# Degree sums and the check for negative weights on TensorE and ScalarE, and the first edge stage's residual split between ScalarE and VectorE

**Profile.** One profiled execution on the slowest core, in us unless ns is written; L12 is line 12 of the kernel. 1 busy time (PEld: TensorE's weight loads), 2 busy tenths in 40 slices (PEclk: granted clock), 3 DMA queues, 4 the chain that ended last, 5 costly groups with the idle time before them and its releaser, 6 DMA issues. The chain is left out here.

```text
span 1448.8 us, 22439 instructions
## 1 busy us (share of the span) xinstructions
PE 1167.5 (81%) x5132; PEld 578.5 (40%) x5132; DVE 1092.7 (75%) x2078; ACT 898.0 (62%) x1340; POOL 758.2 (52%) x796
## 2 busy tenths in 40 slices
PE   3556465999999999999997769997666777777776
PEld 2345453333333333333332447443542333333333
DVE  5799774788888888888885766233535999999997
ACT  2344456677777777777773457332656777767674
POOL 3477664688788878888875422366222221221220
PEclk9577777999999999999998979999797999999998
DMA  8311112455444444545551000000002333333332
GB/s 225 85 47 40 54 40 97 158 175 169 173 177 163 176 176 164 179 171 166 178 170 47 0 1 1 0 0 0 1 19 64 105 109 102 104 115 95 109 111 75
DMA packets 102642, 146.30 MB, mean 101 GB/s; under 512 B 18404, under 2 KB 57512, under 8 KB 102568
## 3 DMA queue, kind: packets, MB, share of 16 engines
q1 hardware_dynamic: 99592, 140.92, 30.2%
q10 hardware_dynamic: 2976, 4.59, 1.1%
HBM read 107.29 MB, written 38.17 MB: 100 GB/s over the span
## 5 line engine op out<-in xcount | busy, mean ns | idle before, releaser
L1543 PE MATMUL PS<-WORK,WT 128*128 128x512 f32 x448 | 220.9, 616 | 0.2 <-DVE WORK L952 0.2
L1725 PE MATMUL PS<-WORK 128*128 128x512 bf16 x576 | 144.0, 387 | 85.0 <-ACT PS L1389 82.8
L952 DVE SCALAR_TENSOR_TENSOR WORK<-PS,COLB,WORK 128x1024 f32<-128x1024 f32 x112 | 143.8, 1284 | 83.3 <-PE PS L1543 82.4
L1266 ACT ACTIVATE WORK<-PS,COLB 128x1024 f32<-128x1024 f32 x112 | 124.7, 1114 | 130.2 <-PE PS L1568 130.2
L687 POOL TENSOR_TENSOR WORK<-WORK 128x512 f32<-128x512 f32 x112 | 142.1, 1269 | 88.9 <-DVE WORK L952 88.9
L1125 DVE SCALAR_TENSOR_TENSOR WORK<-PS,WORK 128x1024 f32<-128x1024 f32 x112 | 136.9, 1223 | 35.0 <-PE PS L1725 23.6
L1226 ACT ACTIVATE WORK<-X,STAT 128x128 f32<-128x128 f32 (+1 forms) x256 | 105.5, 485 | 76.7 <-DVE STAT L881 75.8
L957 DVE TENSOR_TENSOR WORK<-PS,WORK 128x1024 f32<-128x1024 f32 x112 | 137.2, 1225 | 13.1 <-PE PS L1554 1.6
L1389 ACT COPY PS<-WORK 128x1024 f32<-128x1024 f32 x96 | 97.7, 1018 | 73.9 <-DVE WORK L1125 72.3
L766 POOL TENSOR_TENSOR WORK<-YR,WORK 128x1024 f32<-128x1024 bf16 (+1 forms) x16 | 34.1, 2130 | 208.7 <-ACT WORK L1399 208.7
L1554 PE MATMUL PS<-WORK 128*128 128x512 bf16 x576 | 141.5, 382 | 0.0
(11 more groups left out here) (221 smaller groups left out, 2323.2 us busy)
## 6 DMA issues: line engine op xcount, KB each, us to landing
WORK<-neighbour_squares SPq DMA_DIRECT2D x112, 512.0 KB, 3.8
one_hots<-WORK SPq DMA_DIRECT2D x112, 256.0 KB, 2.9
WORK<-one_hots SPq DMA_DIRECT2D x112, 256.0 KB, 2.6
WORK<-adj_dram SPq DMA_DIRECT2D x32, 256.0 KB, 3.0
WORK<-neighbour_parts SPq DMA_DIRECT2D x448, 3.0 KB
out_dram<-X SPq DMA_DIRECT2D x16, 256.0 KB, 2.8
late_maps<-WORK SPq DMA_DIRECT2D x16, 192.0 KB
WORK<-late_maps SPq DMA_DIRECT2D x32, 64.0 KB, 1.9
```

The source lines that it names most:

```text
L952: nc.vector.scalar_tensor_tensor(M[w], bank(3, 2), b2c, GS, ALU.add, ALU.mult).then_inc(s_l1["prod"], 1)
L1266: nc.scalar.activation(SP[w], bank(1, 2).rearrange("p (g e) -> p g e", g=2), ACT.Exp, bias=b1c)\
L1543: last = mm(bank(3 + g), WT[:, W2, :], SP[w][:, g, :], start=True, stop=True)
L1725: last = mm(bank(2 * u + g), g4(PARTS[v][:, w, 1, :], (q // 3) * 2 + g), OHB[u][:, g * GC:(g + 1) * GC], start=False, stop=True, skip_grou ...
```

**Old kernel.**

| what | value |
|---|---|
| median of 3 runs | 1445.9 us |
| the profiled execution's own time | 1450.57 us |
| its span in the trace | 1448.8 us |
| TensorE busy | 1167.5 us, 81% |
| VectorE busy | 1092.7 us, 75% |
| ScalarE busy | 898.0 us, 62% |
| GpSimd busy | 758.2 us, 52% |
| mean granted TensorE clock, of full speed | 0.923 |
| VectorE busy in 20 to 30 us and 30 to 40 us (preparation) | 9.86 and 9.00 us |
| VectorE busy in 90 to 100 us (edge stage) | 9.48 us |
| ScalarE busy in 90 to 100 us | 3.49 us |
| TensorE busy in 90 to 100 us | 5.36 us |

**Task.**

```python
h = relu(layernorm(x))
degree = sum(adj, axis=2)
d_norm = 1 / sqrt(degree + 1e-8)
support = einsum('bnm,bmd->bnd', d_norm[:, :, None] * adj * d_norm[:, None, :], h)
x = x + support @ W + b
```

**Change tried.** ScalarE writes relu(-adj) of each group in bf16 (BELOW). TensorE sums it over the rows into one bank, over all groups, and makes the row sums of `adj` by four matmuls per group against a column of ones. VectorE adds the epsilon for four groups at once from the bank, and takes one maximum of the summed negative parts. The two reductions of every group on VectorE are gone. In the edge stage ScalarE scales the product from its bank into a new buffer (XS), in four operations of 128x128, and VectorE adds the buffer XB to it in one operation of 128x512. The waits follow these moves. Two semaphores of later stages are shared under another name.

```diff
             def ranks(t):                                   # VectorE, preparation
-                r4 = t % 4
-                dve.wait_ge(s_adj[r4], (t - r4) * 4 + 16)
-                nc.vector.reduce_sum(DEG[:, bass.ds(t * GB, GB)], by4(ADJ[r4]), AX.X).then_inc(s_deg, 1)
-                nc.vector.tensor_reduce(MINA[:, bass.ds(t * GB, GB)], by4(ADJ[r4]), AX.X, ALU.min).then_inc(s_deg, 1)
-                if t % 4 == 3:
-                    part = DEG[:, (t - 3) * GB:(t + 1) * GB]
-                    dve.wait_ge(s_deg, t * 2 + 2)
-                    nc.vector.tensor_scalar(part, part, DEG_EPS, None, ALU.add).then_inc(s_prep, 1)
+                if t % 4 == 0 and t:
+                    degrees(t // 4 - 1)
+
+            def degrees(k):
+                cols = slice(k * 4 * GB, (k + 1) * 4 * GB)
+                dve.wait_ge(s_sum, (k + 1) * 4)
+                nc.vector.tensor_scalar(DEG[:, cols], bank(3 + k % 2 * 4)[:, cols], DEG_EPS, None, ALU.add).then_inc(s_prep, 1)
...
             prepared(ranks, lists)
+            degrees(G // 4 - 1)
+            nc.vector.reduce_max(CHK[:, 3:4], bank(2), AX.X).then_inc(s_prep, 1)
...
             def load_adj(t, u, r4):                         # SyncE
-                sp.wait_ge(s_deg, due(t * 2 - 6))
+                sp.wait_ge(s_deg, due(t - 3))
...
             def store(t):                                   # ScalarE, preparation
+                act.wait_ge(s_adj[t % 4], t // 4 * 16 + 16)
+                act.wait_ge(s_sum, due(t - 1))
+                nc.scalar.activation(BELOW[t % 2], ADJ[t % 4], ACT.Relu, scale=-1.0).then_inc(s_deg, 1)
                 store_at(t, t % 2)
...
+            def sums(t):                                    # TensorE, preparation
+                if active(t, G):
+                    pe.wait_ge(s_at, t + 1)
+                    pe.wait_ge(s_deg, t + 1)
+                    mm(bank(2), onesb[:, :], BELOW[t % 2], start=(t == 0), stop=True, skip_group_check=True)
+                    if t % 4 == 0 and t > 4:
+                        pe.wait_ge(s_prep, t // 4 - 1)
+                    for q in range(GB):
+                        last = mm(bank(3 + t // 4 % 2 * 4)[:, t * GB + q:t * GB + q + 1], AT[:, t * GC + q * N:t * GC + (q + 1) * N],
+                                  ones[:, 0:1], start=True, stop=True, skip_group_check=True)
+                    last.then_inc(s_sum, 1)
+
+            def transposed(t):
+                ranks(t, t % 2, t % 4)
+                sums(t - 1)
+            prepared(transposed, lists)
+            sums(G - 1)
             pe.wait_ge(s_w, 16 * LOADS)
-            pe.wait_ge(s_at, G)
+            pe.wait_ge(s_prep, 5)
...
             def layer0(t, u):                               # VectorE, edge stage
                 h = t - 3
                 if active(h, G):
-                    dve.wait_ge(s_p2[2], due(h + 1))
+                    dve.wait_ge(s_p2[5], due(h + 1))
                     dve.wait_ge(s_p2[4], due(h + 1))
-                    for q in range(GB):
-                        last = nc.vector.scalar_tensor_tensor(
-                            X[:, bass.ds(h * GC + q * D, D)], bank(2 + (1 - u))[:, q * D:(q + 1) * D],
-                            DEG[:, bass.ds(h * GB + q, 1)], XB[1 - u][:, q * D:(q + 1) * D],
-                            ALU.mult, ALU.add)
-                    last.then_inc(s_p2[3], 1)
+                    nc.vector.tensor_tensor(X[:, gsl(h)], XS[1 - u], XB[1 - u], ALU.add).then_inc(s_p2[3], 1)
...
             def layer0(t, u):                               # ScalarE, edge stage, at the end of the step
+                e = t - 3
+                if active(e, G):
+                    act.wait_ge(s_p2[2], due(e + 1))
+                    act.wait_ge(s_p2[3], due(e - 1))
+                    for q in range(GB):
+                        last = nc.scalar.activation(XS[1 - u][:, q * D:(q + 1) * D], bank(2 + (1 - u))[:, q * D:(q + 1) * D],
+                                                    ACT.Copy, scale=DEG[:, bass.ds(e * GB + q, 1)])
+                    last.then_inc(s_p2[5], 1)
-            with_lists(layer0, 2, lists, EARLY, FIRST1)
+            with_lists(layer0, 3, lists, EARLY, FIRST1)
...
-                    pe.wait_ge(s_p2[3], due(e - 1))         # TensorE, edge stage, before W0
+                    pe.wait_ge(s_p2[5], due(e - 1))
...
-            nc.vector.tensor_reduce(CHK[:, 3:4], MINA[:, :], AX.X, ALU.min).then_inc(s_chk, 1)
```

**Estimate beforehand.** The prediction took a chain from VectorE through ScalarE and back to bound each edge stage step. From 1445.9 us it added 15 for the edge stage and took off 2, giving 1459 us, range 1447 to 1471 us.

**After the run.** Run time went up by 2.4%.

The changed kernel takes 1480.6 us (median of 4 runs, 1477.92 to 1482.43) against 1445.8 us before (4 runs, 1444.23 to 1449.53): 34.8 us more, a ratio of 1.0235 with a 95% interval of 1.0209 to 1.0261. I had forecast 1459 us and a range that ends at 1471 us.

The account below looks back on a forecast made before the run.

Parts of the forecast that it names:

- The closed chain in the edge stage: First edge stage: VectorE's add waits for ScalarE's scaling, behind normalising and copy that VectorE releases in the same step; 15 us lost.
- Its size: Edge stage loss: seven steps with lists at 1.6 us, six without at 0.5, about 1 us at the end, 15 us.
- The step without lists: Edge stage step without list work: from 4.06 us to about 4.6 us, 0.5 more.
- the four scalings: ScalarE's scalings in each edge stage step: between 1.06 and 1.65 us, taken as 1.35 us together.
- normalising and copy together: ScalarE's work ahead of the scalings in an edge stage step: about 1.65 + 0.55 us.
- The step with lists: Edge stage step with list work: from 8.15 to about 9.75 us, 1.6 more, by an unfilled idle stretch before the add.
- The term that was mis-sized: VectorE's one 128x512 add per edge stage step, replacing four operations of 1.12 us together: estimated at 0.65 us.
- The preparation: the step that failed: Preparation: reductions leave VectorE, some 9.5 us where it was the limit; with TensorE's added matmuls only 1 to 2 us gained.
- the other side: Preparation gives back 9.5 us, scalings take 0.27 us each, edge stage loses only 6 us: about 1442 us; faster 0.09.

**Why the prediction was wrong.**

**The main cause.** The change made both of its stretches longer: 12.2 us in the preparation, because TensorE became its limit, and 19.8 us in the edge stage, because VectorE's residual add was tied to ScalarE work that VectorE itself releases late in the same step. The kernel with only the preparation changed took 1457.9 us and the one with only the edge stage changed 1466.6 us, against 1444.4 us before; the two losses of 13.5 and 22.2 us make up the 34.8 us measured. The direction was forecast, the size was not: 13 us expected. In the forecast nearly all of it came from the edge stage, and the preparation stood on the side of the gains.

**The closed chain in the edge stage: right in kind.** The forecast was that the add must wait for normalising, copy and scaling behind VectorE's own release. The trace shows VectorE idle for 1.64 us before each add in the steady steps. With the scaling moved ahead of the normalising, and not a microsecond of work less, the stage fell from 123.5 to 107.9 us (103.7 before). So the place of the scaling, not its amount, cost 15.6 us; 4.2 us of the loss stay with it in the better place.

**Its size: 15 us forecast, 19.8 measured.** The step without lists came out as forecast (4.66 us, 4.6 forecast), but by luck, since errors cancelled: the four scalings took 1.13 us and not 1.35, normalising and copy together 2.01 us from the start of the one to the start of the scalings and not 2.20, and the add took 1.18 and not 0.65. The step with lists took 10.09 us, not 9.75. The term that was mis-sized is the add: beside GpSimd's bias addition, which reads two operands from SBUF as the add does, it takes 1.18 us, and 0.69 us where GpSimd is quiet. With that addition left out the 16 adds took 0.69 to 0.75 us, the step with lists 9.72 us, and the stage 117.3 us. Before, the four operations with one operand in PSUM took 1.12 us together in every step, and it was a 4-column product on VectorE that was held up beside the same addition of GpSimd, in the steps without lists:

```profile
90.76 1.27 POOL L650 TENSOR_TENSOR WORK<-X,ROWB 128x512 f32<-128x512 f32 x1
90.82 1.23 DVE L879 TENSOR_TENSOR STAT<-STAT 128x4 f32<-128x4 f32 x1
```

After the change that product takes 0.15 us, so the hold-up moved from there to the add. It was 1.08 us in six steps and is 0.49 us in thirteen, some 6.5 us either way. The forecast let it vanish; it did not become dearer. What is new in the stage is VectorE's wait, 13 x 1.64 = 21.3 us, of which the shorter add (0.69 us for 1.12, its hold-up apart) takes back 13 x 0.43 = 5.6 us. By whole steps the loss is 7 x 1.94 with lists and 6 x 0.60 without, 17.2 us, and the rest, 2.6 us, lies at the ends of the loop. The Trainium skill, page "SBUF — State Buffer", section "SBUF: two separate sides", says that a GpSimd operation that reads SBUF and a VectorE operation with two SBUF inputs take turns for one pair of ports, each for its whole instruction. The delays in these traces agree: GpSimd's addition, begun at 97.02 us, ends at 98.28, and the add, begun at 97.65, ends at 98.83. With the scaling moved ahead the add starts first, and GpSimd's root takes 1.46 us instead of 1.02.

**The preparation: the step that failed.** I had forecast a gain of 1 to 2 us, noting that TensorE gets five matmuls more a group but giving them no price. It lost 12.2 us. The trace has the price: 2.88 us a group, of which 1.57 us are the degree sums and 0.43 us the check, with TensorE busy in 10.00 of 10 us. With the row sums back on VectorE and only the check on TensorE (ScalarE's part of it unchanged) the preparation ended 18.7 us earlier, at 46.4 us, 6.6 us before the original's 53.0, and the kernel took 1461.4 us. Two things made the sums dear. One fp32 matmul of a single column is two instructions, and each loads 128x128 weights for one column of result: eight loads a group for four columns of sums. And TensorE stayed at 1.2 GHz throughout: its 512-column matmul took up 0.43 us in every group. With that matmul issued four times a group, the clock rose at 24 us, the eight instructions of the sums took 0.81 us instead of 1.57, and a group took 2.15 us instead of 2.88 with more work in it.

**What bounded the other side.** The case for a faster kernel was that the preparation gives back 9.5 us of reductions. With the check alone moved it gave back 6.6 us, so the VectorE limit was real; the sums on TensorE cost 18.7 us, almost three times that. The scalings did run at 0.28 us each, as that case had it, but the edge stage lost 19.8 us and not 6.

**What a load of weights costs.** The Trainium skill, page "TensorE: Matmul & The Clock Gate", section "LDWEIGHTS (loading the stationary operand)", prices a load by its columns over 1.2, in ns, which makes an estimated 107 ns for 128 columns. At the higher clock the sums' instructions stand 0.81 / 8 = 0.10 us apart, which agrees; at the lower one they stand 0.196 us apart, and there the measurement decides. By the page's figure the eight loads would be an estimated 0.86 us a group.

**Left open.** Of the preparation's 12.2 us, no run separates the lower clock from the added work over the whole stretch, since the clock rose in the middle only, and the begin was then 64.38 us. The begin itself lay between 63.51 and 65.15 us in kernels with the preparation of the change, and at 52.22 and 52.98 us with that of before, so the 12.2 us are good to some 2 us. The later stages, whose code is the same, differ by some microseconds from execution to execution, and the 3.2 us gained ahead of the second layer were not traced to a cause.

**What to carry to other kernels.**

Before moving work to an idle engine, find what releases it there and what waits for it: in an engine that works in program order the place alone can decide, as here, where a stage with the same work lost 19.8 us with the scalings in one place and 4.2 us with them in another. Price a matmul of few columns by its weight loads and its fp32 passes, read from rows of the same kernel, and at the lower clock; here a reduction of 0.68 us on VectorE was cheaper than eight such loads at 1.57 us. And when an operation's operand moves from PSUM to SBUF, look at what GpSimd does at that moment.

**What the runs showed of the hardware that was not expected.**

- TensorE was busy in 10.00 of 10 us for thirty microseconds, mostly with one-column matmuls and transposes, and stayed at 1.2 GHz (512 columns in 0.43 us). With the check's 512-column matmul issued four times a group it rose to 2.4 GHz at 24 us (512 columns in 0.22 us) and was back at the lower level by 48.8 us, after a gap of 1.33 us that ended at 46.4 us. The Trainium skill, page "TensorE: Matmul & The Clock Gate", section "Part 1: The HAM clock gate", ties the level to how busy TensorE has been. This trace differs, with TensorE busy in 10.00 of 10 us at the lower level, and the measurement decides.
- With the degree sums off TensorE and the check's matmul once a group the clock rose too: at 23.57 us the matmul takes 0.38 us, after 0.63 us at 22.47 us.
- The clock column read 1.00 in these windows of the preparation at both levels, so the spacing of matmuls of known width was the surer reading. Four of the 512-column matmuls took 1.91 us at 18.10 us, where the column reads 1.00, and 1.89 us at 53.02 us, where it reads 0.50.
- Adding 3 x 512 columns a group to an engine that was the limit shortened the group from 2.88 to 2.15 us once the clock had risen.
- GpSimd's operation on 4 columns took 1.46 us instead of 1.02 when a VectorE add of two SBUF operands had started 0.1 us before it.
